# Expert layers: gathers issued between the scatters, six groups ahead

### What does this kernel compute?

```python
_, topk_idx = jax.lax.top_k(logits + router_bias, K)         # 4 of 64 experts
tok_table = jnp.zeros((E, CAP + 1), jnp.int32).at[e_s, slot].set(t_s)[:, :CAP]   # CAP = 32
xg = flat[tok_table]                                          # gather
g = jnp.einsum('ecd,efd->ecf', xg, gate_w)
u = jnp.einsum('ecd,efd->ecf', xg, up_w)
y = jnp.einsum('ecf,edf->ecd', jax.nn.silu(g) * u, down_w)
out = jnp.zeros_like(flat).at[tok_table.reshape(-1)].add((y * w_table[..., None]).reshape(-1, d))
# then two shared experts over all tokens are added to out
```

### Which lines change?

The first six gathers of a layer are issued as before. Each of the other ten is issued in the scatter loop: ahead of the scatter of group g GpSimd waits until TensorE has finished the gate and up matmuls of group g and issues the gather of group g + 6. The number of transfers, their sizes and buffers are the same, and no other engine's program changes.

```diff
+GATHERS_AHEAD = 6
...
-                for g in range(GROUPS):
+
+                def gather(g):
                     pool.indirect_dma_start(
                         out=xg[:, g], out_offset=None, in_=xn_dram,
                         in_offset=bass.IndirectOffsetOnAxis(ap=token_of[:, g:g + 1], axis=0),
                         bounds_check=N - 1, oob_is_err=False).then_inc(xg_in[g], 16)
+
+                for g in range(GATHERS_AHEAD):
+                    gather(g)
                 pool.wait_ge(rows_ready, l + 1)
                 pool.wait_ge(cleared, (l + 1) * 16)
                 for g in range(GROUPS):
+                    if g + GATHERS_AHEAD < GROUPS:
+                        pool.wait_ge(gu_mm, l * GROUPS + g + 1)
+                        gather(g + GATHERS_AHEAD)
                     pool.wait_ge(yg_done, l * GROUPS + g + 1)
                     pool.indirect_dma_start(
                         out=z_dram, out_offset=bass.IndirectOffsetOnAxis(ap=row_of[:, g:g + 1], axis=0),
```

### What did one profiled run look like?

How to read it: one execution, slowest core, us unless ns; L and a number is a source line. 1 busy time by engine, 2 the same in 40 slices (tenths; PEclk the granted TensorE clock), 3 DMA queues, 4 the chain that set the end, 5 groups by cost and what they waited for, 6 DMA issues and landing times.

```text
span 812.0 us, 12835 instructions
## 1 busy us (share of the span) xinstructions
PE 742.1 (91%) x4370; PEld 453.8 (56%) x4370; DVE 510.8 (63%) x1462; ACT 315.2 (39%) x821; POOL 210.3 (26%) x227
## 2 busy tenths in 40 slices
PE   5759999999999999989999889995999998879998
PEld 3336656566665656556778544664344545454456
DVE  5557878787868778784323875466454545186735
ACT  2335555554555455553211133301135544432420
POOL 1342333232333323230000127704110000005750
PEclk9789999999999999999999999998679999989999
DMA  8900100010000000000009433266000000010336
GB/s 324 303 1 27 40 2 0 1 65 0 0 0 26 0 0 0 0 1 1 1 0 414 192 108 96 94 216 207 1 1 2 1 2 1 2 52 26 99 123 205
DMA packets 23374, 53.43 MB, mean 66 GB/s; under 512 B 3996, under 2 KB 16671, under 8 KB 22944
## 3 DMA queue, kind: packets, MB, share of 16 engines
q1 hardware_dynamic: 19968, 44.33, 15.5%
q0 software_dynamic: 3360, 8.48, 3.3%
HBM read 45.71 MB, written 15.73 MB: 76 GB/s over the span
## 4 chain that ended last, share of the span: by engine, by line
PE 69%; DVE 16%; issue 4%; ACT 4%; POOL 3%; DMA 3%; SPq 1%; POOLq 0%; DVEq 0%; ACTq 0%
PE ps L1258 10%; PE ps L1211 8%; PE ps L1275 8%; PE ps L1225 6%; PE ps L1235 5%; PE ps L1386 5%; PE ps L1354 4%; PE ps L1609 3%; DVE b_qk L942 3%; PE ps L1459 2%; PE ps L1688 2%; PE ps L1290 2%; PE ps L1703 2%; ACT probs L615 1%; DVE area L1077 1%
## 5 line engine op out<-in xcount | busy, mean ns | idle before, releaser
L1211 PE MATMUL ps<-w_qkv_a,xnT 128*128 (+2 forms) x256 | 94.0, 513 | 7.0 <-ACT nq L597 6.3
L873 DVE TENSOR_REDUCE negmax<-ps 128x1 f32<-128x512 f32 (+3 forms) x128 | 56.9, 486 | 64.6 <-PE ps L1261 64.6
L1258 PE MATMUL ps<-kT,qT 128*128 128x512 f32 (+3 forms) x256 | 89.9, 473 | 1.6 <-DVE qT L839 1.0
L942 DVE TENSOR_REDUCE b_qk<-ps 128x2 f32<-128x1024 f32 (+1 forms) x64 | 49.9, 820 | 48.8 <-PE ps L1391 48.8
L498 POOL TENSOR_TENSOR hrs<-hve,half 128x5 f32<-128x5 f32 x32 | 38.7, 1208 | 158.0 <-DVE hneg L854 158.0
L1275 PE MATMUL ps<-pT,vA 128*128 128x512 f32 (+3 forms) x256 | 75.9, 439 | 0.0
L1211 PEld LDWEIGHTS ps<-w_qkv_a,xnT 128*128 128x128 f32 x256 | 48.6, 200 | 43.4 <-issue 35.5
L615 ACT ACTIVATE probs<-ps,negmax 128x512 f32<-128x512 f32 (+3 forms) x128 | 67.0, 561 | 10.5 <-DVE negmax L873 10.5
L478 POOL TENSOR_TENSOR ln_rs<-ln_ve,half 128x4 f32<-128x4 f32 x8 | 8.5, 1068 | 237.2 <-DVE ln_ve L757 237.2
L571 ACT ACTIVATE oT<-ps 128x512 f32 (+1 forms) x32 | 19.1, 598 | 122.2 <-PE ps L1235 122.2
L492 POOL TENSOR_TENSOR ma<-nq,rotA 128x512 f32<-128x512 f32 x32 | 44.8, 1401 | 81.4 <-ACT nq L597 81.4
(11 more groups left out here) (166 smaller groups left out, 1348.0 us busy)
## 6 DMA issues: line engine op xcount, KB each, us to landing
z_rows<-in_nought SPq DMA_DIRECT2D x2, 4096.0 KB, 17.0
xg<-z_rows SPq DMA_DIRECT2D x16, 512.0 KB, 4.5
w_down<-in_w_down SPq DMA_DIRECT2D x1, 4096.0 KB, 12.9
w_qkv_a<-in_w_qkv SPq DMA_DIRECT2D x4, 768.0 KB, 6.4
w_gate<-in_w_gate SPq DMA_DIRECT2D x4, 512.0 KB, 3.8
w_o<-in_w_o SPq DMA_DIRECT2D x1, 2048.0 KB, 12.8
xn_rows<-xn SPq DMA_DIRECT2D x4, 512.0 KB, 6.4
x_res<-in_x SPq DMA_DIRECT2D x2, 512.0 KB, 6.3
```

The costliest lines, as they stand in the source:

```text
L873: op = dve.tensor_reduce(negmax[:, kp, i4:i4 + 1], wide[:, at:at + (i4 + 1) * P], AX, ALU.max, negate=True)
L942: op = dve.tensor_reduce(bqk[:, b, n, head:head + 2, BD], ps[:, bank:bank + 2, at:at + (n + 1) * P], AX, ALU.max, negate=True)
L1211: mm = pe.matmul(dst, xnT[:, k, col:col + P], w, start=(k == 0), stop=(k == KT - 1))
L1258: pe.matmul(wide[:, at:at + (i4 + 1) * P], qT[:, st, h, i4 * P:(i4 + 1) * P], kT[:, st, 0:(i4 + 1) * P], start=True, stop=False)
```

### How fast was the old version?

| what | before |
|---|---|
| time, median of 3 runs | 815.95 us (810.46 to 819.38) |
| the profiled execution's own time | 813.78 us |
| its span | 812.0 us |
| TensorE matmul busy | 742.1 us (91%) |
| VectorE busy | 510.8 us (63%) |
| ScalarE busy | 315.2 us (39%) |
| GpSimd busy | 210.3 us (26%) |
| chain that ended last | TensorE 69%, VectorE 16%, GpSimd 3%, DMA 3% |

### What was expected?

TensorE was to wait for late gathers, issued in pairs with scatters by GpSimd: 6.1 us late less 1.4 given back, taken as 4.6 us a layer, 9.2 us over two layers, giving 825.5 us, range 819 to 831.

### Did it help?

Slower: a run takes 1.8% more time than it did.

| | before | after |
|---|---|---|
| time, median of 10 runs | 815.85 us (810.46 to 823.84) | 831.95 us (825.2 to 833.64) |
| ratio | | 1.0185, 95% interval 1.0149 to 1.0221 |
| span of the profiled execution | 812.0 us | 828.5 us |
| mean granted TensorE clock there | 0.962 | 0.951 |

The account below looks back on a forecast made before the run.

Parts of the forecast that it names:

- Two paces: Expert loop: each late gather costs GpSimd a pair of issues, 2.6 us, against TensorE's 1.77 us a group; gathers 8 on late.
- What becomes the last to end: End of expert loop: hidden tiles end at 538.0, not 531.87; z rows, landed by 534.8, are no longer waited for.
- 6.1 less 1.4: Per expert layer: TensorE gets gather 15 6.1 us late; former waits for rows give back 1.4; taken as 4.6 us.
- the issue time of gather 15: GpSimd, expert loop: gather 15 issued at about 498.0 + 17 x 1.3 = 520.1, landing 2.9 us later at 523.0.
- the old wait for rows: TensorE's idle time for z rows before the change, 1.17 us and 0.19 before the second tile; forecast to give back 1.4.
- instead of 1.7: GpSimd after gather 6: free at about 496.3, first result copy ends 497.96; idles 1.7 us, all scatters end 1.7 later.
- A lower granted clock: TensorE after the gaps: a lower clock could add 2 us a layer.

### Why was the prediction right in direction and short in size?

**The main cause.** The kernel became slower by 1.85%, 15.1 us, and 12.9 us were lost in the two expert loops. They were lost because GpSimd issues its transfers in program order, and nine of a layer's sixteen gathers now stand behind one scatter or more. The first scatter cannot start before the first result is copied, and then one scatter goes out between any two gathers. So a layer's last gather (gather 15) left 34.9 and 35.9 us after the first, not 20, and TensorE, which took its last rows 30.3 and 30.5 us after the first gather before, took them at 37.9 and 39.0 and idled for them. In the two expert loops this cost 5.8 and 7.1 us. With twelve gathers ahead in place of six, and nothing else changed, the last gather left 24 us after the first, no transposes waited, and the kernel took 817.11 us, not to be told from 816.0 before.

**Two paces, right.** It was said that TensorE would work a group in 1.77 us while a gather with its scatter costs GpSimd 2.6 us, so that gathers would come later and later. The pairs took 2.67 us in the first layer ((518.45 - 497.06) / 8) and 2.69 in the second, and the last transposes waited for a gather in both loops, as forecast.

**What becomes the last to end, right.** It was said that the rows of z, for which TensorE idled 1.17 us before, would no longer be waited for. The trace after has no idle time there, although the last scatter left 4.1 us later after the first gather than before (44.89 against 40.84).

**The size, short.** The forecast was 4.6 us a layer, 9.2 in all, and 825.5 us; the median of 831.95 us lies just above the upper end of its range, 831. (The forecast's own terms, 6.1 less 1.4, make 4.7 a layer and not 4.6, and 815.95 with 9.2 makes 825.2 and not 825.5; neither slip matters to the outcome.) The step that failed is the issue time of gather 15, put at 33.5 us after the first gather for both layers. It was 1.4 and 2.4 us later, for three reasons:

- The first scatter was taken to start as soon as the first result was copied. It started 0.8 us behind the copy (495.73 against 494.48 + 0.44), where GpSimd's gap between two issues without a wait is 0.3 us.
- The second layer was taken to be like the first. There VectorE has the routing shares to work out ahead of the first result, and its copy ends 12.19 us after the first gather and not 11.33; this could be read from the trace before.
- The pairs took 0.07 to 0.09 us longer than the forecast 2.6, about 0.7 us over eight of them.

The second layer's first gather and first result copy, as they stood in the trace before:

```profile
744.79 1.11 POOL L538 DMA_INDIRECT xg<-xn_rows,token_of  x1 [0.90 <-DVE token_of L1146]
```

```profile
756.56 0.42 DVE L1164 COPY xg<-ps 128x256 f32<-128x256 f32 x1
```

With the transposes of the last group (group 15) then late by 7.7 and 8.5 us instead of 6.1, and 1.9 and 1.3 us given back by the old wait for rows, the loops come to 12.9 us. The scatters lost more too, 4.1 and 5.4 us instead of 1.7: ahead of the first scatter GpSimd waited 2.9 and 3.4 us beyond its usual gaps, and 0.8 and 1.0 us more for a late group's result. That lies off the path.

**What stays open.** The other 2 to 3 us (15.1 by the ratio, 16.1 by the medians) are not settled. The stretch between the two expert loops took 209.5 us in the profile before and 216.1 after, but 214.2 with twelve gathers ahead, where no loop stalled. This stretch was longer by its clock and not by waiting: with 1419 matmuls in each, TensorE was busy 184.7 us at a mean granted clock of 0.92 before and 191.9 us at 0.87 after, and with twelve gathers ahead 189.9 us at 0.89. Why the clock was lower there, and whether a stalled first loop has a part in it, stays open. A lower granted clock was named in the forecast as a cost of up to 2 us a layer. Inside the changed loops it fell after a gap of 2.79 us (0.66 from 505 to 510 us), and TensorE still had time to wait for later gathers, so it cost nothing there that shows. With eight gathers ahead in place of six the low clock fell on the last steps of the loops, where it cost 1.35 and 2.35 us.

**Issue and landing.** The transfer's row on GpSimd lasts 1.0 us, but in the first expert loop gathers landed 2.9 us (median) after issue before the change and 2.8 after it. The Trainium skill, page "Perfetto Trace Analysis", section "DMA Instruction — SWDGE (GPSIMD)", says that the profiled end of such an instruction is the end of descriptor generation and not of the data's movement; the trace agrees.

### What carries over to other kernels?

When one engine issues two kinds of transfer in order, write down the place of each in its queue: a transfer that can only go after a result holds up all that stand behind it, even those that were ready. Prefetch is deep enough when the last load's place in that order, times the issue interval, with the waits and the landing, comes before the consumer wants it; here twelve ahead was enough and eight was not. Where an issuer never idles, as GpSimd did not in the loop before, another order does not bring the end of its queue forward: with twelve ahead the last scatter left 41.3 and 40.7 us after the first gather, against 40.8 and 40.6 before.

### What was not expected of the hardware?

- Where the first scatter really had to wait for the first result, it started 0.8 us behind the end of that copy, in both layers and in every run with six or eight gathers ahead; without a wait the gap to the transfer before it is 0.3 us.
- Landing times have a tail: the gathers whose landing the trace shows took from 2.8 to 4.8 us with the change, and from 2.7 to 4.5 before it. The gather issued at 499.81 landed 4.8 us later, and TensorE idled 2.79 us for it. With all gathers first, no such delay showed on TensorE.
